# The projections of the next batch moved ahead of the values of the first half, and VectorE's maximum spread among them

### What does this kernel compute?

```python
B, C, H, W = (32, 256, 32, 32)

def _qkv_attention(q, k, v):
    b, c, h, w = q.shape
    scores = jnp.einsum('bchw,bcHW->bhwHW', q, k)
    scores = scores.reshape(b, h, w, h * w) / math.sqrt(c)
    attn = jax.nn.softmax(scores, axis=-1).reshape(b, h, w, h, w)
    return jnp.einsum('bhwHW,bcHW->bchw', attn, v)

qkv = jnp.einsum('oc,bchw->bohw', w_in, x) + b_in[None, :, None, None]
q, k, v = jnp.split(qkv, 3, axis=1)
h = _qkv_attention(q, k, v)
out = jnp.einsum('oc,bchw->bohw', w_out, h) + b_out[None, :, None, None]
return out + skip          # skip is x
```

### What was edited?

TensorE's 12 projections of batch b+1 come right behind the scores of half 1 of batch b, and the values of half 0 behind them. ScalarE rounds the first half of the next image after the fourth score tile of half 1 is taken and the second half after projection 0; it then takes all projections ahead of the exponentials of half 1. VectorE takes the maximum over the key tiles of half 1 (K), then the four pieces of its spread (Q: turn and reduce, move, gather, spread) and the subtractions (M) with the low parts of the projections (P) among them. GpSimd computes the low part of the next image before and after the residual of half 1 of the last batch, and the sums later. The first batch has an order of its own; the last keeps its order but for two places on GpSimd.

```diff
@@ -68,20 +68,18 @@
 
 
 
-    ACT_ORDER = "E0 E1 R0 E2 R1 E3 P0 P1 P2 R2 P3 P4 P5 R3"
-    DVE_ORDER = "M0 M1 M2 M3"
-
-    ACT_ORDER_FIRST = "P0 E0 P1 P2 E1 P3 R0 P4 P5 P6 P7 E2 P8 R1 P9 E3 P10 P11 R2 R3"
-    DVE_ORDER_FIRST = "M0 P0 M1 P1 P2 M2 P3 P4 P5 M3 P6 P7"
-
-    assert CHUNKS == 4 and CB == 2 and PROJ >= 10
+    ACT_ORDER = "P0 X1 P1 P2 P3 P4 P5 P6 P7 P8 P9 P10 P11 E0 R0 E1 R1 E2 R2 E3 R3"
+    DVE_ORDER = "K1 K2 K3 K4 K5 K6 K7 P0 Q0 P1 P2 Q1 P3 Q2 P4 P5 Q3 P6 P7 M0 P8 M1 P9 M2 P10 M3 P11"
+
+    ACT_ORDER_FIRST = "P0 X1 P1 P2 e0 P3 P4 r0 P5 P6 P7 e1 r1 e2 r2 e3 r3 P8 P9 P10 P11 E0 R0 E1 R1 E2 R2 E3 R3"
+    DVE_ORDER_FIRST = "K1 K2 K3 P0 K4 P1 P2 K5 P3 K6 P4 K7 P5 P6 P7 Q0 Q1 Q2 Q3 M0 M1 M2 M3 P8 P9 P10 P11"
+
+    assert CHUNKS == 4 and CB == 2 and PROJ == 12
 
     PROJECTIONS_FIRST = [p for p in PROJECTIONS if p[0] == "g"] + [p for p in PROJECTIONS if p[0] == "v"]
 
     def order(text):
-        steps = [(step[0], int(step[1:])) for step in text.split()]
-        done = sum(kind == "P" for kind, _ in steps)
-        return steps + [("P", t) for t in range(done, PROJ)]
+        return [(step[0], int(step[1:])) for step in text.split()]
 
 
 
@@ -326,18 +324,17 @@
                 if not first:
                     add_residual(b - 1, 0, 1 - par)
                 if first:
-                    pool.wait_ge(e_lo, 1)
-                for c in range(1 if first else 0, CHUNKS):
+                    for th in range(HALVES):
+                        split_x(b + 1, th)
+                for c in range(CHUNKS):
                     split_p(h, 0, c)
                 if not first:
+                    if not last:
+                        split_x(b + 1, 0)
                     add_residual(b - 1, 1, 1 - par)
-                    sum_chunk(h, 0, 1)
-                if not last:
-                    for th in range(HALVES):
-                        split_x(b + 1, th)
-                if first:
-                    sum_chunk(h, 0, 1)
-                for c in range(2, CHUNKS):
+                    if not last:
+                        split_x(b + 1, 1)
+                for c in range(1, CHUNKS):
                     sum_chunk(h, 0, c)
                 sum_pair(h)
 
@@ -437,24 +434,15 @@
                 for kt in range(KT):
                     take_scores(b, 0, kt)
 
-                early = RING if first else 0
-                for kt in range(early):
-                    take_scores(b, 1, kt)
                 if not first:
                     keep_residual(b, par)
-                if first:
-                    for c in range(CHUNKS):
-                        exp_chunk(h, 0, c)
-                        round_p(h, 0, c)
-                else:
                     exponentials(h, 0)
-                for kt in range(early, KT):
+                for kt in range(KT):
                     take_scores(b, 1, kt)
                     if not first and kt < 2:
                         round_p(h, 0, CHUNKS - 2 + kt)
-                if not last:
-                    for th in range(HALVES):
-                        round_x(b + 1, th)
+                    if kt == 3 and not last:
+                        round_x(b + 1, 0)
                 if last:
                     for c in range(CHUNKS):
                         exp_chunk(h + 1, 1, c)
@@ -465,6 +453,12 @@
                             exp_chunk(h + 1, 1, n)
                         elif kind == "R":
                             round_p(h + 1, 1, n)
+                        elif kind == "e":
+                            exp_chunk(h, 0, n)
+                        elif kind == "r":
+                            round_p(h, 0, n)
+                        elif kind == "X":
+                            round_x(b + 1, n)
                         else:
                             round_proj(b + 1, 1 - par, n)
 
@@ -498,11 +492,13 @@
             def quad(a):
                 return slice(SQ * a, SQ * (a + 1))
 
-            def gather_max(h):
+            def move_max(h):
 
                 dve.wait_ge(qmax_ready, h + 1)
                 for a in range(1, QUADS):
                     nc.vector.tensor_copy(quads[quad(0), a, :], quads[quad(a), 0, :]).then_inc(qmax_moved, 1)
+
+            def gather_max(h):
                 dve.wait_ge(qmax_moved, (QUADS - 1) * (h + 1))
                 for a in range(QUADS):
                     nc.vector.reduce_max(m[quad(a), :], quads[quad(0), :, :].rearrange("p a b -> p b a"),
@@ -565,12 +561,6 @@
                 part = s[j][:, CHUNK * c:CHUNK * (c + 1), :]
                 nc.vector.tensor_tensor(part, part, mb[:].unsqueeze(1).broadcast_to([P, CHUNK, QH]),
                                         ALU.subtract).then_inc(sub_done, 1)
-
-            def split_first(h, j):
-                part = slice(0, CHUNK)
-                dve.wait_ge(e_hi, 1)
-                nc.vector.tensor_tensor(e["lo"][:, part, :], s[j][:, part, :], e["hi"][:, part, :].bitcast(F32),
-                                        ALU.subtract).then_inc(e_lo, 1)
 
             def split_proj(b, par, t, tiles=PROJECTIONS):
                 dve.wait_ge(proj_hi, PROJ * b + t + 1)
@@ -665,6 +655,7 @@
 
             def maximum_everywhere(h):
                 quad_max(h)
+                move_max(h)
                 gather_max(h)
                 spread_max(h)
 
@@ -678,15 +669,13 @@
                         divide(b - 1, 0, [SCALES + kt - 1])
                 maximum_everywhere(h)
                 for c in range(CHUNKS):
-                    if first and c == CHUNKS - 1:
-                        split_first(h, 0)
                     subtract_max(h, 0, c)
                 if not first:
                     divide(b - 1, 1, range(DIVIDE))
-                for kt in range(1, KT):
-                    max_step_of(b, 1, kt)
-                maximum_everywhere(h + 1)
                 if last:
+                    for kt in range(1, KT):
+                        max_step_of(b, 1, kt)
+                    maximum_everywhere(h + 1)
                     for c in range(CHUNKS):
                         subtract_max(h + 1, 1, c)
                     dve.wait_ge(sum_step, SUMS * (h + 1))
@@ -708,6 +697,10 @@
                     for kind, n in order(DVE_ORDER_FIRST if first else DVE_ORDER):
                         if kind == "M":
                             subtract_max(h + 1, 1, n)
+                        elif kind == "K":
+                            max_step_of(b, 1, n)
+                        elif kind == "Q":
+                            (quad_max, move_max, gather_max, spread_max)[n](h + 1)
                         else:
                             split_proj(b + 1, 1 - par, n)
 
@@ -863,10 +856,10 @@
                     values(b - 1, 1, 1 - par)
                 for kt in range(KT):
                     scores(b, 1, kt)
-                values(b, 0, par)
                 if not last:
                     for t in range(PROJ):
                         project(b + 1, 1 - par, t)
+                values(b, 0, par)
 
             batch(0, 0, first=True)
             with pe.Fori(0, B // 2 - 1) as i:
```

### Where does the old version spend its time?

One profiled execution on the slowest core, in us unless ns is written; L12 is line 12 of the kernel. 1 busy time (PEld: TensorE's weight loads), 2 busy tenths in 40 slices (PEclk: granted clock), 3 DMA queues, 4 the chain that ended last, 5 costly groups with the idle time before them and its releaser, 6 DMA issues.

```text
span 1772.2 us, 27873 instructions
## 1 busy us (share of the span) xinstructions
PE 1766.2 (100%) x8510; PEld 1493.5 (84%) x8510; DVE 1384.0 (78%) x2569; ACT 1176.0 (66%) x1793; POOL 1439.0 (81%) x645
## 2 busy tenths in 40 slices
PE   9999999999999999999999999999999999999998
PEld 8888888888888888888888888888888888888887
DVE  5877877778877788777787777877778777788778
ACT  5777666676666666767667677676676666666664
POOL 1998777977779877788777897777977779877787
PEclk9999999999999999999999999999999999999999
DMA  2011111011110111100111101111011110111000
GB/s 75 1 49 48 47 36 47 12 47 47 46 37 21 38 47 47 36 31 28 47 47 36 47 12 47 47 36 47 12 47 47 42 41 17 42 47 47 36 24 36
DMA packets 36353, 68.51 MB, mean 39 GB/s; under 512 B 2800, under 2 KB 3184, under 8 KB 36336
## 3 DMA queue, kind: packets, MB, share of 16 engines
q1 hardware_dynamic: 35664, 68.30, 11.1%
q10 hardware_dynamic: 672, 0.00, 0.0%
HBM read 34.74 MB, written 33.55 MB: 39 GB/s over the span
## 4 chain that ended last, share of the span: by engine, by line
PE 98%; DVE 1%; issue 0%; ACT 0%; DVEq 0%; POOL 0%; POOLq 0%
PE ring L726 59%; PE pv L800 38%; DVE s L566 0%; PE pv L816 0%; DVE mx L532 0%; PE ring L841 0%; PE pv L809 0%; PE mb L809 0%; DVE rb L561 0%; DVE qs L538 0%; DVE dsum_t L536 0%; PE mx L809 0%; DVE mx L528 0%; PE ring L832 0%; PE ring L846 0%
## 5 line engine op out<-in xcount | busy, mean ns | idle before, releaser
L287 POOL TENSOR_TENSOR e_lo<-s,e_hi 128x1024 fp32r<-128x1024 f32 x254 | 603.5, 2413 | 300.7 <-ACT e_hi L414 300.7
L400 ACT ACTIVATE s<-ring,sk 128x512 f32<-128x512 f32 x512 | 351.5, 689 | 259.6 <-PE ring L726 258.0
L407 ACT ACTIVATE s<-s 128x1024 f32<-128x1024 f32 x256 | 271.3, 1060 | 254.5 <-DVE s L566 250.3
L800 PE MATMUL pv<-e_hi,v_lo 128*128 128x512 f32 x1008 | 392.2, 389 | 0.0
L800 PE MATMUL pv<-e_lo,v_hi 128*128 128x512 f32 x1008 | 392.1, 389 | 0.0
L800 PE MATMUL pv<-e_hi,v_hi 128*128 128x512 f32 x1008 | 392.1, 389 | 0.0
L489 DVE TENSOR_TENSOR mx<-mx,s 128x512 f32<-128x512 f32 x384 | 268.0, 698 | 111.3 <-ACT s L400 105.4
L726 PE MATMUL ring<-x_hi,g_lo 128*128 128x512 f32 x1024 | 315.7, 389 | 0.0
L726 PE MATMUL ring<-x_lo,g_hi 128*128 128x512 f32 x1024 | 315.5, 389 | 0.0
L726 PE MATMUL ring<-x_hi,g_hi 128*128 128x512 f32 x1024 | 315.4, 389 | 0.0
L299 POOL TENSOR_TENSOR dsum<-dsum,s 128x1024 f32<-128x1024 f32 x126 | 304.0, 2412 | 13.8
(11 more groups left out here) (95 smaller groups left out, 2366.2 us busy)
## 6 DMA issues: line engine op xcount, KB each, us to landing
raw<-in_x SPq DMA_DIRECT2D x64, 512.0 KB, 4.5
out<-o SPq DMA_DIRECT2D x63, 512.0 KB, 2.8
win<-in_L_conv_w_in SPq DMA_DIRECT2D x1, 512.0 KB, 3.7
out<-o SPq DMA_DIRECT2D x2, 256.0 KB, 2.2
wout<-in_L_conv_w_out SPq DMA_DIRECT2D x1, 256.0 KB, 6.3
win<-in_L_conv_w_in SPq DMA_DIRECT2D x1, 256.0 KB, 6.5
bv_row<-in_L_conv_b_in SPq DMA_DIRECT2D x1, 128.0 KB, 7.1
bin<-in_L_conv_b_in ACTq DMA_DIRECT2D x1, 3.0 KB, 3.9
```

The costliest lines, as they stand in the source:

```text
L287: nc.gpsimd.tensor_tensor(e["lo"][:, part, :], s[j][:, part, :], e["hi"][:, part, :].bitcast(F32), ALU.subtract).then_inc(e_lo, 1)
L400: nc.scalar.activation(s[j][:, kt, :], ring[kt % RING][:], ACT.Identity, bias=sk[:, kt:kt + 1]).then_inc(scores_out, 1)
L407: nc.scalar.activation(s[j][:, part, :], s[j][:, part, :], ACT.Exp, scale=SCALE).then_inc(exp_done, 1)
L800: last = nc.tensor.matmul(pv[ob][:], v[par][a][:, kt, ob * P:(ob + 1) * P], e[m_][:, kt, :], start=(kt == 0 and i == 0), stop=(kt == KT - ...
```

### How fast was the old version?

| what | value |
|---|---|
| time, median of 3 runs | 1771.86 us (1771.57 to 1774.47) |
| the profiled execution's own time | 1774.04 us |
| its span | 1772.2 us |
| PE busy | 1766.2 us (100%) |
| PEld busy | 1493.5 us (84%) |
| POOL busy | 1439.0 us (81%) |
| DVE busy | 1384.0 us (78%) |
| ACT busy | 1176.0 us (66%) |
| granted TensorE clock, mean | 0.999 |
| share of PE in the chain that ended last | 98% |
| idle time of PE that a wait explains, whole span | 1.0 us, once, at the start |

### Did it help?

Run time went up by 1.7%.

The changed kernel takes 1801.12 us (median of 4 runs, 1800.4 to 1804.34) against 1771.88 us for the kernel before in the same comparison: a ratio of 1.0166, with a 95% interval of 1.0154 to 1.0178, or 29.2 us more. The profiled execution took 1800.4 us, its span is 1798.6 us.

What follows compares the result with a forecast made beforehand. The prediction took TensorE to bound the kernel; three partly overlapping waits at the projections sum to 0.4 to 0.8 us a batch, likeliest 0.6, over 31 batches 18 us on 1772 us, hence 1790 us, range 1774 to 1801 us.

Steps and rivals of the forecast that it cites:

- The direction: Whole kernel: slower by over 0.2% at chance 0.80, within 0.2% at 0.18, faster by over 0.2% at 0.02.
- TensorE is gapless: Steady batch: stages follow without a gap, 54.76 us; a new order wins at most a few tenths in the first batch.
- the softer timing of the first half's values: Values of half 0: they gain slack that is worth nothing.
- GpSimd's low part of the first half: End of half 1's scores, 922.96 us: next image's part ends at 923.1, 0.2 to 0.3 us late with the handover.
- The low part of the second half: Inside the projections: wanted 5.6 us in, ready at about 5.7 us, a few tenths late.
- The ring: Before the sixth projection: its bank, wanted near 928.1, comes free near 928.5, after VectorE's turn and reduction (about 1.5 us).
- The sum: Each batch: the waits partly cover each other and sum to 0.4 to 0.8 us, 0.6 in the likeliest case.
- Over 31 batches: Whole loop: the likeliest 0.6 us a batch, taken over 31 batches, is 18 us, hence 1790 us.

### Why was the prediction wrong in size?

The time was forecast at 1790 us with a range up to 1801; it is 1801.12, 29.2 us above before. The direction held, and so did the mechanism in the steady batches; the first batches were put far too low.

The main cause of the measured outcome: TensorE had no idle time to give back, and the projections now stand where their inputs and their banks are not ready. In each of 29 steady batches TensorE stands twice, and the batch takes 55.51 us instead of 54.76, 21.8 us in all; the first two batches lose 6.8 us more. With three moves on the other engines (the next image's first low part ahead of the fourth split on GpSimd, its second half's rounding ahead of projection 0 on ScalarE, two low parts of projections ahead of the turn of the maximum on VectorE) and TensorE's new order kept, the batch is back at 54.76 us and the kernel at 1776.94 us. (A split is the subtraction by which GpSimd or VectorE gets the low part of an operand from its rounded high part; the ring is the four PSUM banks through which projections and scores pass.)

- **TensorE is gapless, so no order can win in the steady batch.** Right. With all three moves the stretch from batch 2 to the end took 1648.54 us, the very time of the kernel before; the softer timing of the first half's values was worth nothing.
- **GpSimd's low part of the first half comes 0.2 to 0.3 us late.** Right in place and size. Projection 0 started 0.29 us later than it could. Its first pair of matmuls took 0.56 us instead of 0.45, as the first weight load started only with its matmul (882.86 and 882.87): 0.40 us a batch in all. With GpSimd's order alone mended, the steady batches fell by 0.43 us each and the kernel took 1784.28 us.
- **The low part of the second half is a few tenths late.** Right in place, but smaller and hidden. The prediction's own times, 5.7 us against 5.6, gave a tenth. The part landed at 888.65 us, where the seventh projection would have wanted it at about 888.6; held up by the wait before it, that projection started at 888.91. The lateness showed when VectorE's order alone was mended: the kernel took 1802.04 us, no less than with the change, and the wait of 0.26 us ahead of the sixth projection had become one of 0.24 ahead of the seventh.
- **The ring: the turn and reduction ahead of projection 1 keep a bank.** Right in place, about half the 0.4 us that its times gave: 0.22 us late, and about 0.1 more for the late weights. With both this and the low part of the second half mended, 0.31 us a batch went and the kernel took 1793.84 us.
- **The sum: 0.6 us a batch in the likeliest case.** Too small. It measured 0.75, inside the 0.4 to 0.8 that I had allowed, over 29 steady batches 21.8 us: 4.4 us more than at 0.6. The late weights behind each wait, about 0.1 us twice, were not in it.
- **"Over 31 batches": the step that failed.** I gave the first batches the price of a steady one, 1.2 us for two. They cost 6.8, and these 5.6 us are the larger part of the miss. In the first batch of the loop GpSimd came late: its last three splits of batch 0's first half had waited for ScalarE, which took projections first, until 55.96 us, and from there its work stood in a row. Its residual ended at 92.56 us and only then came the four splits, and the low part that projection 0 wanted ended at 104.3. TensorE stood for 4.38 us and then ran at a granted clock of 0.59, which cost 1.3 us more; a wait of 0.96 us at 72.89, for a late sum on GpSimd by way of ScalarE, is most of the rest. With GpSimd's order mended the wait of 4.38 us fell to 2.14 us, and the first two batches to 102.19 us from 105.77, with 98.98 before. The wait of 0.96 us was there in that run too, and no run took away all that the first batches lose. I had read only steady batches from the trace, and no row of the first ones.

### What carries over to other kernels?

When one engine is gapless, a new order of its work can only open waits: list for each moved piece what it needs and when the last input lands, and add to each wait the weight load that could not be done ahead. Waits in a row can hide one another: here mending VectorE's order alone gained nothing (1802.04 us against 1801.12), and mending it together with the hidden wait gained 7.3 us. So look for the next input to land behind the wait before calling a cause false. Sum the first batches by themselves: here GpSimd's queue was not yet in its steady phase, and the wait of 4.38 us was paid a second time in the clock, with 1.3 us.

### What did the runs show of the hardware?

- A stand of TensorE of 4.38 us was followed by a granted clock of 0.59 over 3.6 us; with the wait cut to 2.14 us by GpSimd's new order, the granted clock was 1.00 right after it (101.8 to 104.4 us, and on to 108.4). How long the lower clock lasts differed: behind stands of 4.38 to 4.42 us the first two projections took 4.19 us in one profiled execution and 5.28 us in two others, against 2.85 us behind the stand of 2.14 us.
- The first two matmuls of 512 columns behind a wait start 0.56 us before the next pair, where a pair in the stream takes 0.453: a short wait cost TensorE about 0.1 us more than the time it stood.
- A subtraction of 128x1024 float32 took 2.407 us on GpSimd and 1.213 us on VectorE. The Trainium skill, "Trainium Architecture — The Big Picture", section "The five engines, in one table", calls GpSimd two times slower than VectorE for streaming elementwise work; the trace agrees (1.98). Five of them in a row are what made TensorE wait ahead of projection 0 in the steady batches: with the fourth split put behind the low part, that wait was gone.
